# Token-layout projections in the front, expert outputs added one token tile at a time, and matmuls of constants ahead of some score units

### What is the reference?

```python
mod = (_silu(c) @ wmod).reshape(2, 6, 1, -1)
sa, ca, ga, sb, cb, gb = (mod[:, 0], ..., mod[:, 5])     # ga, gb pushed away from zero
h = _layernorm(x) * (1 + ca) + sa
q, k, v = h @ Wq, h @ Wk, h @ Wv          # split in 16 heads of 8
q, k = _apply_rope(q), _apply_rope(k)     # pairs of features are turned by an angle of the position
scores = q @ k.T / 8 ** 0.5               # each head, causal
x = x + ga * (softmax(scores) @ v) @ Wo
h = _layernorm(x) * (1 + cb) + sb
idx = argmax(h @ sign(sigs).T, axis=-1)
x = x + gb * (h @ W[idx] + b[idx])        # all eight products are computed, one is kept
```

### Which lines change?

The q and k projections of a chunk become four matmuls of one token tile each, with tokens on the partitions and q and k side by side; the swapped weights are gone, as the swap is now in VectorE's reading of the result (`rotate`). GpSimd adds the two products, and eight transposes (`rt`) bring the sum back to features on the partitions; ScalarE and VectorE then split it. The position table is 64 KB in place of 1 MB. The upper half of the first group's stacks (`HI`) is no longer built by selection matmuls but loaded from DRAM. Chunks 2 and 3 get banks of their own. VectorE adds the expert products of one token tile at a time, with two running sums that are added at the end (nine instructions for eight), and they are spread over group 7; the second norm and transposes of chunk 2 move into group 7, and the norm of chunk 3 to VectorE. Ahead of the units 1 to 13 of group 0 TensorE runs two matmuls of constants, ahead of the units 5 to 11 of group 1 one; the unit overwrites what they write.

The diff, cut to its core (blank lines left out; what is not shown are bank tables, counters, new semaphores and the matching order on ScalarE):

```diff
-BEFORE = [("small",), ("mod",), ("x", 0), ("q", 0), ("x", 1), ("k", 0), ("v", 0), ("q", 1), ("gates",), ("k", 1), ("v", 1)]
-BEFORE += [("sel", LO, pair, ten) for pair in range(2) for ten in range(2)]
+BEFORE = [("small",), ("mod",), ("x", 0), ("qk", 0), ("x", 1), ("v", 0), ("qk", 1), ("gates",), ("rt", 0), ("v", 1), ("rt", 1)]
+BEFORE += [("sel", pair, ten) for pair in range(2) for ten in range(2)]
 BEFORE += [("unit", 0, n) for n in range(NLO)]
-BEFORE += [("sel", HI, pair, ten) for pair in range(2) for ten in range(2)]
-BEFORE += [("x", 2), ("unit", 0, 5), ("unit", 0, 6), ("q", 2), ("k", 2), ("mx", 0, LO), ("unit", 0, 7), ("v", 2), ("unit", 0, 8),
-           ("x", 3), ("unit", 0, 9), ("unit", 0, 10)]
-GAP = [("unit", 0, 16), ("unit", 0, 17), ("q", 3), ("k", 3), ("unit", 1, 0), ("v", 3), ("unit", 1, 1), ("mx", 0, HI), ("unit", 1, 2),
-       ("sums", 0, LO), ("unit", 1, 3), ("unit", 1, 4)]
-GAP_PV = {("unit", 0, 16): 0, ("unit", 0, 17): 1, ("q", 3): 2, ("unit", 1, 0): 3}
-STAGES = ("heads", "wo", "xt", "scores", "choice", "bias")
-STAGES_AT = {(4, 2): ("heads", 0), (4, 4): ("wo", 0), (4, 11): ("xt", 0), (4, 12): ("scores", 0), (4, 14): ("choice", 0), (4, 16): ("bias", 0),
-             (5, 2): ("heads", 1), (5, 4): ("wo", 1), (5, 11): ("xt", 1), (5, 12): ("scores", 1), (5, 14): ("choice", 1), (5, 16): ("bias", 1),
-             (7, 12): ("heads", 2), (7, 13): ("wo", 2),
-             (7, 2): ("y", 0, 0), (7, 3): ("y", 0, 1), (7, 6): ("y", 0, 2), (7, 7): ("y", 0, 3),
-             (7, 8): ("y", 1, 0), (7, 9): ("y", 1, 1), (7, 14): ("y", 1, 2), (7, 15): ("y", 1, 3)}
-AFTER = [("xt", 2), ("scores", 2), ("choice", 2), ("bias", 2), ("sums", LAST, HI), ("y", 2, 0), ("heads", 3), ("wo", 3), ("y", 2, 1), ("y", 2, 2), ("y", 2, 3),
-         ("xt", 3), ("scores", 3), ("y", 3, 2), ("choice", 3), ("y", 3, 3), ("bias", 3), ("y", 3, 0), ("y", 3, 1)]
+BEFORE += [("x", 2), ("qk", 2), ("mx", 0, LO), ("unit", 0, 5), ("unit", 0, 6), ("rt", 2), ("unit", 0, 7), ("v", 2), ("unit", 0, 8)]
+GAP = [("unit", 0, 14), ("unit", 0, 15), ("x", 3), ("unit", 0, 16), ("unit", 0, 17), ("qk", 3), ("unit", 1, 0), ("unit", 1, 1), ("mx", 0, HI), ("v", 3),
+       ("unit", 1, 2), ("rt", 3), ("sums", 0, LO), ("unit", 1, 3), ("unit", 1, 4)]
+GAP_PV = {("unit", 0, 14): 0, ("x", 3): 1, ("unit", 0, 16): 2, ("unit", 1, 0): 3}
+STAGES_AT = {(4, 2): [("heads", 0)], (4, 4): [("wo", 0)], (4, 11): [("xt", 0)], (4, 12): [("scores", 0)], (4, 14): [("choice", 0)], (4, 16): [("bias", 0)],
+             (5, 2): [("heads", 1)], (5, 4): [("wo", 1)], (5, 11): [("xt", 1)], (5, 12): [("scores", 1)], (5, 14): [("choice", 1)], (5, 16): [("bias", 1)],
+             (7, 0): [("y", 0, 0)], (7, 1): [("y", 0, 1)], (7, 3): [("y", 0, 2)], (7, 5): [("y", 0, 3)], (7, 7): [("y", 1, 0)], (7, 9): [("y", 1, 1)],
+             (7, 11): [("heads", 2)], (7, 12): [("y", 1, 2), ("wo", 2)], (7, 15): [("y", 1, 3)], (7, 17): [("xt", 2)]}
+AFTER = [("scores", 2), ("pv", 13), ("pv", 14), ("choice", 2), ("pv", 15), ("bias", 2), ("sums", LAST, HI), ("y0", 2, 0), ("heads", 3), ("y", 2, 0),
+         ("wo", 3), ("y", 2, 2), ("y", 2, 1), ("xt", 3), ("scores", 3), ("y", 2, 3), ("choice", 3), ("y", 3, 2), ("bias", 3), ("y", 3, 0), ("y", 3, 3), ("y", 3, 1)]
+SUMS_AFTER = [("unit", 5, 8), ("unit", 6, 8)]
+MOMENTS_AFTER = [("unit", 5, 10), ("unit", 6, 10)]
+SPARE = {(0, n): 2 for n in range(1, 14)}
+SPARE.update({(1, n): 1 for n in range(5, 12)})
+NORM_AT = {4: 18, 5: 18, 7: 30}
...
-            def projection(c, ten):
-                m = (("q", c), ("k", c))[ten]
+            def projection(c):
+                m = ("qk", c)
                 claim(m)
                 pe.wait_ge(*taken(("x", c)))
                 if c == 0:
                     pe.wait_ge(wqk_in, 32)
-                    pe.wait_ge(wturn_ready, 2)
-                pe.matmul(bank(BANKS[m][0]), wqkv[:, D * ten:D * ten + D], ht[c % 2][:], start=True, stop=True)
-                pe.matmul(bank(BANKS[m][1]), wturn[:, D * ten:D * ten + D], ht[c % 2][:], start=True, stop=True).then_inc(filled, 1)
+                if c == 3:
+                    pe.wait_ge(p_ready, NFLO)
+                for t in range(CT):
+                    last = pe.matmul(bank(BANKS[m][t // 2])[:, 2 * D * (t % 2):2 * D * (t % 2 + 1)], ht[c % 2][:, P * t:P * t + P],
+                                     wqkv[:, 0:2 * D], start=True, stop=True)
+                    if t == 1:
+                        last.then_inc(qk_half, 1)
+                last.then_inc(filled, 1)
+            def rotated_transposes(c):
+                m = ("rt", c)
+                claim(m)
+                pe.wait_ge(added, 2 * c + 2)
+                for ten in range(2):
+                    for t in range(CT):
+                        last = pe.transpose(bank(BANKS[m][ten])[:, P * t:P * t + P], roped[:, t, D * ten:D * ten + D], ident[:])
+                last.then_inc(filled, 1)
...
-                    if u:
-                        pe.wait_ge(kq_in[par][hl], 64 * ((u + par) // 2))
+                    if u or n:
+                        pe.wait_ge(kq_in[par][hl], 64 * (u // 2 + (1 if par or hl else 0)))
                     else:
-                        pe.wait_ge(*taken(("sel", hl, 1, 0)))
-                        pe.wait_ge(*taken(("sel", hl, 1, 1)))
-                        if n == 0:
-                            pe.wait_ge(*taken(("sel", hl, 0, 1)))
-                            pe.wait_ge(const_done, 3)
+                        for pair in range(2):
+                            for ten in range(2):
+                                pe.wait_ge(*taken(("sel", pair, ten)))
+                        pe.wait_ge(const_done, 3)
                 banks = [bank(i) for i in BANKS[m]]
+                for i in range(SPARE.get((u, n), 0)):
+                    pe.matmul(banks[i % 2], ident_bf[:], causal_bf[:].rearrange("p m k -> p (m k)"), start=True, stop=True)
...
+            def rotate(c):
+                tile0, m = CT * (c % 2), ("qk", c)
+                if c == 0:
+                    dve.wait_ge(rope_in, 16)
+                for h in range(2):
+                    if h:
+                        dve.wait_ge(*full(m))
+                    else:
+                        dve.wait_ge(qk_half, c + 1)
+                    if c:
+                        dve.wait_ge(added, 2 * (c - 1) + h + 1)
+                    cos, sin = [rope_sb[:, w, tile0 + 2 * h:tile0 + 2 * h + 2, :] for w in range(2)]
+                    both = bank(BANKS[m][h]).rearrange("p (t h d) -> p t h d", t=2, d=DK)
+                    turned = rot_b[:, h, :, :].rearrange("p t (h d) -> p t h d", d=DK)
+                    nc.vector.tensor_tensor(rot_a[:, h, :, :].rearrange("p t (h d) -> p t h d", d=DK), both,
+                                            cos.rearrange("p t (o d) -> p t o d", o=1).broadcast_to([P, 2, 2 * HEADS, DK]), ALU.mult)
+                    for odd in range(2):
+                        last = nc.vector.tensor_tensor(turned[:, :, :, odd:DK:2], both[:, :, :, 1 - odd:DK:2],
+                                                       sin[:, :, odd:DK:2].rearrange("p t (o d) -> p t o d", o=1).broadcast_to([P, 2, 2 * HEADS, DK // 2]), ALU.mult)
+                    last.then_inc(dve_took if h else rot_ready, 1)
+            def first_rests(c):
+                m = ("rt", c)
+                for ten in range(2):
+                    dve.wait_ge(part1, 2 * c + ten + 1)
+                    if c:
+                        dve.wait_ge(part3, 2 * (c - 1) + ten + 1)
+                    last = nc.vector.tensor_tensor(resid[:, ten, :], bank(BANKS[m][ten]), parts[:, c % 2, ten, 0, :], ALU.subtract)
+                    last.then_inc(dve_took if ten else res1, 1)
...
+            def last_norm():
+                dve.wait_ge(rstd2, 4)
+                dve.wait_ge(*full(("xt", 2)))
+                for t in range(CT):
+                    last = nc.vector.tensor_scalar(xh[:, t, :], x2[3][:, t, :], mv[7][:, t, 0:1], rstd[7][:, t:t + 1], ALU.subtract, ALU.mult)
+                last.then_inc(xh2_ready, 1)
...
-            def add_experts(e, t0):
-                pair = Y_DVE.index((e, t0)) // 2
+            def add_experts(e, t):
+                i, m, x2_tile, odd = Y_DVE.index((e, t)), ("y", e, t), x2[e][:, t, :], odd_sum[:, Y_DVE.index((e, t)) % 2, :]
                 dve.wait_ge(*taken(("bias", e)))
                 dve.wait_ge(oh_ready, e + 1)
+                dve.wait_ge(*full(m))
                 for k in range(EXPERTS):
-                    for t in (t0, t0 + 1):
-                        m = ("y", e, t)
-                        if k == 0:
-                            dve.wait_ge(*full(m))
-                        else:
-                            dve.wait_ge(acc_step, 14 * pair + 2 * (k - 1) + (t - t0) + 1)
-                        nc.vector.scalar_tensor_tensor(out=x2[e][:, t, :], in0=bank(BANKS[m][k // 4])[:, P * (k % 4):P * (k % 4) + P],
```

(94 more changed lines are left out.)

221 lines of the change are left out of this document (105 added, 116 removed).

### Where does the old version spend its time?

The page is one execution under the profiler, slowest core; times in us unless marked ns, Lnnn a source line. Parts: engine busy times, 40 slices in busy tenths (PEclk is TensorE's granted clock), DMA queues, the critical chain, the costliest instruction groups (busy, mean ns, idle before and its releaser), DMA issues.

```text
span 378.8 us, 7083 instructions
## 1 busy us (share of the span) xinstructions
PE 304.5 (80%) x2598; PEld 122.0 (32%) x2614; DVE 246.5 (65%) x427; ACT 214.8 (57%) x439; POOL 121.2 (32%) x234
## 2 busy tenths in 40 slices
PE   3986876948989889989878987898998776987762
PEld 2441332411333332333333432333333221443330
DVE  4577358685888778888797877687861445242444
ACT  4544427127577677877768674867782323552540
POOL 4571126134148154252350034005121100120723
PEclk9985588975999999999999996999998688976997
DMA  7451023040150110200200110011000000000000
GB/s 220 127 180 32 2 89 120 2 167 3 43 192 21 43 45 3 66 21 4 84 2 3 44 45 0 3 43 44 3 3 1 2 28 0 3 28 0 0 29 29
DMA packets 20326, 16.80 MB, mean 44 GB/s; under 512 B 2458, under 2 KB 19652, under 8 KB 20292
## 3 DMA queue, kind: packets, MB, share of 16 engines
q1 hardware_dynamic: 20144, 15.95, 13.4%
q10 hardware_dynamic: 148, 0.39, 0.3%
HBM read 8.80 MB, written 7.34 MB: 43 GB/s over the span
## 4 chain that ended last, share of the span: by engine, by line
PE 51%; DVE 23%; ACT 7%; issue 7%; POOL 6%; DMA 3%; SPq 1%; DVEq 0%; ACTq 0%; POOLq 0%
PE pv L558 14%; DVE pmax L945 11%; PE ring L500 8%; PE ring L617 8%; PE st L538 7%; DVE x L1002 5%; POOL prob L1135 3%; PE ring L506 3%; ACT prob L743 3%; DMA x_sb<-in_L_attn_x 2%; PE ring L567 2%; ACT prob L783 2%; PE ring L457 1%; ACT xh L688 1%; PE ring L610 1%
## 5 line engine op out<-in xcount | busy, mean ns | idle before, releaser
L743 ACT ACTIVATE prob<-st 128x512 f32<-128x512 f32 x288 | 157.3, 598 | 82.3 <-PE st L538 81.3
L945 DVE TENSOR_REDUCE pmax<-ring 128x2 f32<-128x1024 f32 (+2 forms) x144 | 171.3, 1220 | 47.3 <-PE ring L500 46.3
L558 PE MATMUL pv<-prob,vg 128*32 128x256 f32 (+2 forms) x1152 | 94.4, 412 | 1.2
L1135 POOL TENSOR_SCALAR_AFFINE_SELECT prob<-prob 128x512 f32<-128x512 f32 x64 | 39.6, 638 | 166.5 <-ACT prob L743 166.4
L500 PE MATMUL ring<-ks,qs 48*128 48x128 bf16 (+2 forms) x640 | 60.3, 278 | 17.4 <-DVE pmax L945 14.9
L538 PE MATMUL st<-qs,ks 51*128 51x512 bf16 (+3 forms) x384 | 65.5, 342 | 4.5 <-ACT prob L743 4.4
L1002 DVE SCALAR_TENSOR_TENSOR x<-ring,onehot,x 128x128 f32<-128x128 f32 x96 | 25.9, 343 | 32.8 <-PE ring L617 32.8
L500 PEld LDWEIGHTS ring<-ks,qs 48*128 48x128 bf16 x640 | 21.3, 96 | 68.1 <-issue 34.2
L558 PEld LDWEIGHTS pv<-prob,vg 128*32 128x32 f32 x1152 | 24.7, 111 | 38.5 <-issue 27.6
L617 PE MATMUL ring<-wffn_g,h2t 128*128 128x512 f32 x56 | 32.0, 707 | 3.2 <-DVE x L1002 2.7
L538 PEld LDWEIGHTS st<-qs,ks 51*128 51x128 bf16 x384 | 21.9, 96 | 26.0 <-ACT prob L743 14.1
(11 more groups left out here) (151 smaller groups left out, 263.5 us busy)
## 6 DMA issues: line engine op xcount, KB each, us to landing
parts_dram<-parts SPq DMA_DIRECT2D x8, 384.0 KB, 2.9
qs<-parts_dram SPq DMA_DIRECT2D x28, 96.0 KB, 2.1
ks<-parts_dram SPq DMA_DIRECT2D x28, 96.0 KB, 2.2
parts_dram<-parts SPq DMA_DIRECT2D x8, 256.0 KB, 2.8
x_sb<-in_L_attn_x SPq DMA_DIRECT2D x4, 256.0 KB, 5.9
rope_sb<-in_rope SPq DMA_DIRECT2D x2, 512.0 KB, 6.9
parts_dram<-parts SPq DMA_DIRECT2D x8, 128.0 KB, 2.6
out_x<-x SPq DMA_DIRECT2D x3, 256.0 KB, 2.3
```

What stands on the lines that cost most here:

```text
L558: last = pe.matmul(pv[VW * s:VW * s + VW, a:z], vg[par][:, j, s, :], prob[:, f % PB, col + a - off:col + z - off], start=(b in (0, NBLO)), ...
L743: nc.scalar.activation(prob[:, n % PB, :], st[:, n % SB, :], ACT.Exp, scale=SCALE).then_inc(p_ready, 1)
L945: nc.vector.tensor_reduce(dst, src, AX_X, ALU.max).then_inc(dve_took, 1)
L1135: nc.gpsimd.affine_select(out=d, in_=d, compare_op=ALU.is_ge, fill=0.0, base=0, pattern=[[0, GH], [1, P]], channel_multiplier=-1).then_inc ...
```

### How fast was the old version?

| what | value |
| --- | --- |
| median of three runs | 381.09 us |
| the profiled execution's own time | 380.52 us |
| its span in the trace | 378.8 us |
| mean granted TensorE clock | 0.895 |
| busy TensorE, VectorE, ScalarE, GpSimd | 304.5, 246.5, 214.8, 121.2 us |
| busiest group on VectorE: row maxima | 144 instructions, 171.3 us |
| busiest group on ScalarE: exponentials | 288 instructions, 157.3 us |
| VectorE adding expert products | 96 instructions, 25.9 us |

### What did the forecast say?

VectorE was taken to set the pace in the front, TensorE to wait for its additions in group 7, and the middle to stay unchanged. 381.1 - 8 - 9 - 3 = 361 us, 8 times in 10 between 352 and 371.

### Faster or slower?

The edit saved 6.9% of the run time.

The changed kernel takes 354.33 us, the median of four runs (352.99 to 355.63), against 380.88 us for the kernel before (four runs, 378.30 to 381.50). The ratio is 0.9315 with a 95% interval of 0.9259 to 0.9370: 26.5 us or 6.9% less.

What follows compares the result with a forecast made beforehand.

Steps and rivals of the forecast that it cites:

- minus 8 in the front: Front: of two VectorE gaps, 7.8 us, 6 us would be gained, and 2 us more for chunk 3.
- minus 9 in group 7: Group 7: single tiles spread over the beats end TensorE's 11.2 us of waits; chunk 2's norm and transposes take some back.
- minus 3 in the end: End: chunk 2's norm, 1.53 us, leaves the chain and the last two tiles stop waiting for each other; minus 3 us.
- three times 3.72 us or 11.2 us: Group 7: both pairs of banks are held three times until VectorE has added two tiles in alternation.
- the spreading over the beats: Group 7: single tiles spread over the beats let TensorE work on through the additions; part of the minus 9 us.
- 6 us of the two idle stretches of VectorE: Front: VectorE idles 5.08 us while upper stacks are built and 2.74 us while chunk 2 is projected; 6 us gained.
- 2 us for chunk 3: Front: a further gain of 2 us for chunk 3, within the minus 8 us.
- The term that failed: Front, path to the first unit: gains GpSimd's addition and eight transposes, loses little else; counted as nothing.
- The reason given for the idle stretches,: Front: selection matmuls go, projections need half the columns, and constants keep TensorE fuller, so the clock may rise.
- The way to a slower kernel: Late upper stacks, clock at 0.50 with constants delaying group 0's units, slower single sums: 385 us; slower by over 0.2%, chance 0.05.

Runs made afterwards that it cites:

- Two other traces in which TensorE waits as before: The kernel before with only the constants added, 377.04 us, and the kernel before with only banks of their own for chunk 2, 376.33 us.
- the four made from it: Changed kernel without constants, 356.75 us; with 960 KB of idle loads, 352.18 us; with upper stacks by matmuls, 356.02 us; without constants and with those matmuls, 360.16 us.

### Why was the prediction right in its sum, and where its steps were off?

The forecast was 361 us, between 352 and 371, as a sum of minus 8 in the front, minus 9 in group 7 and minus 3 in the end. The kernel takes 354.3 us: all three signs held, and the gain of 26.5 us was a third larger than the 20 us forecast.

**The main cause.** The gain came about half from behind the last row maximum and half from ahead of it. Behind it one cause is shown: in the last group, VectorE's expert additions no longer hold both pairs of ring banks, on which TensorE waited. Put alone this is worth as much as the whole change gained there: in the kernel before, with only the additions changed to one token tile at a time, the time fell from 379.4 to 363.2 us (and to 366.7 us with the tiles also spread over the beats), and the stretch after the last row maximum from 97.9 to 78.2 us (83.8 us); the whole change brought it to 83.7 us. TensorE's waits for these additions, in the kernel before from 290 us on (time in all, times, longest), are gone in the kernel with the additions alone changed and the tiles at their old beats:

```profile
PE ring L567 <- DVE x L1002: 4.5, 2, 2.9
PE ring L617 <- DVE x L1002: 2.7, 1, 2.7
```

The rest, 13.2 us, was gained ahead of the last row maximum, nearly all of it before 104 us. Of it 5.8 us go with the constants and the upper stacks loaded from DRAM, as without both the kernel took 360.2 us; the rest is not divided among the other parts.

**Group 7: the mechanism was right, its two sizes were not.** The step said that TensorE stands while two tiles are added in alternation, three times 3.72 us or 11.2 us, of which the norm and transposes of chunk 2, moved in, would take some back, and took minus 9. In the changed kernel group 7 takes 43.4 us in place of 54.0 us, minus 10.7, near the forecast; but two errors offset each other in that. The wait was there and smaller: 3.72 us is how long the additions last, and TensorE stood for them three times, 7.2 us in all (the two rows above); with the additions changed alone its idle time in group 7 fell from 9.4 to 2.0 us. What was left out is the clock. The same 274 matmuls were busy for 44.7 us at a granted clock of 0.84 and for 37.3 us at 1.00 once they no longer waited, another 7.4 us, so that the group shortened by 14.7 us. Two other traces in which TensorE waits as before have 0.87 and 43.4 and 42.9 us, so the clock's part is 5.6 to 7.4 us. It shows right behind a wait: in the kernel before the four expert matmuls that follow the second of the three waits take 3.55 us, in the first of these windows, and the next four 1.93 us, in the second.

```profile
309.70:313.40 3.70, 3.64 (x6) 1.27 (x6) 0.26 (x2) 0.00 (x0) 0.00 (x0) 0.56 0.23 71
313.50:315.60 2.10, 2.10 (x8) 0.77 (x6) 0.31 (x2) 1.57 (x3) 0.00 (x0) 1.00 0.00 0
```

The Trainium skill, TensorE: Matmul & The Clock Gate, section "What's actually happening", describes this gate: throttled by default and released by activity. On the release by activity the traces agree: the clock of group 7 was 0.84 and 0.87 with the waits, and 1.00 in both kernels with the additions alone changed. The step also credited the spreading over the beats; with the tiles left at their old beats group 7 took 39.6 us and spread 39.3 us, so the spreading did nothing. The changed kernel is 4 us above these, as the norm and transposes of chunk 2 are now in its group 7.

**The end: right in size by these two traces, for a reason not borne out.** Minus 3 was forecast, mostly for the norm of chunk 2 leaving the chain, and after the last exponential the kernel takes 40.3 us in place of 43.9 us. But group 7 and the end have to be taken together, as the norm only moved from one to the other. With the additions alone changed and the tiles spread, the two take 83.8 us, at clocks of 1.00 and 0.80; in the changed kernel 83.7 us, at 0.98 and 0.84. The moved norm and the new order of the end have no gain that these runs show, and the clock moves the end more than they do: the same code took 44.5 us at 0.80 and 38.6 us at 0.95. In the changed kernel and the four made from it, which have the same code from the last row maximum on, the two stretches together took 81.0 to 85.7 us.

**The front: minus 8 forecast, minus 13.2 measured.** The terms that the forecast had came out: 6 us of the two idle stretches of VectorE, where the time between the two row maxima of group 0 fell by 4.9 us and the idle stretches from 5.08 and 2.74 us to 1.6 and 1.2 us, and 2 us for chunk 3, where the next stretch fell by 3.0 us. The term that failed is the one put at nothing, the way to the first unit and through the lower units: the lower half of group 0 was done 4.6 us sooner (2.9 us sooner than in the quicker of two other traces of the same front). The last 0.6 us came later.

*The way to the first unit.* The turning began at 12.76 us in place of 15.63 us, because the chunks 2 and 3 of x, whose statistics VectorE takes before it, had landed earlier behind a table of 64 KB than behind one of 1 MB; in five traces with the large table it began at 14.7 to 15.6 us. The first row maximum came 2.5 us sooner, but only 0.8 us sooner than in the quicker of two other traces with the front of before. With 960 KB of idle loads put in the table's place, the lower half of group 0 ended 2.4 us later and the upper half at the same time to 0.1 us, and the kernel took 352.2 us, no longer than without them. So what the smaller table won early did not reach the end.

*The reason given for the idle stretches,* that projections need half the columns, is not what these runs show. The transposes give most of it back: at full clock the four projection matmuls of a chunk took 3.4 us before (four of 0.86 us from start to start), and now the projection takes 1.9 us and its eight transposes 1.0 us. What did shorten the stretch between the row maxima of group 0 are the constants and the loaded upper stacks. Without both it takes 30.3 us, as long as before, and the whole kernel 360.2 us; without the constants alone 356.8 us, with the stacks by matmuls alone 356.0 us, both little above the 354.3 us of the changed kernel for runs that spread over some 2 us. So the two together are 5.8 us of the front's 13.2, of which over 1 us may be the variation between executions. The constants keep the clock up: without them it stood at 0.57 in this stretch, with them at 0.93. That is worth less than the figures suggest, as the constants take TensorE's time too, 0.60 us for two at full clock: without them the stretch grew by 2.0 us only.

The remaining 7.4 us of the front, which stay when both parts are taken away, lie up to the first row maxima of group 0 (3.0 us, of which 0.8 us is lost again by the second), between the second of group 0 and that of group 1 (3.6 us), and after it (1.6 us). By exclusion they belong to the token layout with its smaller table, the new order and the banks of their own. Banks of their own for chunk 2, put alone into the kernel before, gave a ratio of 0.9957 with an interval up to 1.0007; how the 7.4 us divide stays open, and so does what own banks for chunk 3 are worth, which was not tried.

The way to a slower kernel had three conditions. The upper stacks did come through DRAM, 7.2 us from the last third part to landed stacks, and the upper half of group 0 was still done 2.0 us sooner than with the matmuls; the constants did not delay the units: added alone to the kernel before they gave 377.0 us beside 379.4 us, with the clock between the row maxima of group 0 at 0.88 in place of 0.75; and the single sums, 0.26 us a step, were as quick as the pairs.

### What carries over to other kernels?

When a ring of two buffers feeds one slow consumer, let it release each buffer as it finishes with it; interleaving two buffers to hide the latency of dependent steps holds both, and two running sums within one buffer hide it as well. When waits of TensorE are priced, add what its matmuls around them lose to the lower clock: here 7.4 us of idle time taken away gave another 5.6 to 7.4 us of busy time. Price a wait by the idle time of the engine that waits, not by how long the work lasts that it waits for. And read an early event's gain only as far as the next one that waits for something else: the lower half of a group moved by 2.4 us and the upper half by nothing.

### What did the runs show of the hardware that was not expected?

The clock fell in the middle of the span too, in a kernel that had been at full clock for 100 us. The windows of the changed kernel around one such place:

```profile
170.00:180.00 10.00, 9.47 (x114) 4.55 (x113) 8.71 (x11) 7.80 (x16) 5.02 (x12) 1.00 0.15 42
180.00:190.00 10.00, 7.59 (x73) 2.21 (x65) 8.33 (x17) 7.55 (x17) 1.70 (x4) 0.98 0.01 1
190.00:200.00 10.00, 9.21 (x61) 4.45 (x62) 3.68 (x8) 3.86 (x8) 0.00 (x0) 0.51 0.07 17
200.00:210.00 10.00, 9.45 (x115) 3.68 (x118) 8.11 (x9) 6.84 (x15) 3.32 (x8) 1.00 0.24 66
```

After a window in which TensorE was busy for 7.59 us it ran near the lower level, 1.2 GHz, for 10 us, with 61 matmuls where its neighbours have 114 and 115. In the kernel before the clock is 1.00 in every such window from 100 to 230 us, and 0.66 in the one from 230 to 240 us. The same matmuls after group 7 ran at 0.80 in one kernel and 0.95 in another, 6.1 us apart in busy time. Where the clock falls differs between traces of nearly the same program, and by these amounts it is enough to hide or to feign a change of 1%.
